# Attention set up during the projection, the next block's first loads reordered, and an add moved to VectorE

**Profiler page.** The page is one execution under the profiler, slowest core; times in us unless marked ns, Lnnn a source line. Parts: engine busy times, 40 slices in busy tenths (PEclk is TensorE's granted clock), DMA queues, the critical chain, the costliest instruction groups (busy, mean ns, idle before and its releaser), DMA issues. The chain is left out here.

```text
span 6844.3 us, 128548 instructions
## 1 busy us (share of the span) xinstructions
PE 6033.9 (88%) x48057; PEld 4327.1 (63%) x48057; DVE 5830.6 (85%) x4437; ACT 5875.1 (86%) x5994; POOL 143.6 (2%) x217
## 2 busy tenths in 40 slices
PE   7499999999999999999999999999999999935555
PEld 4366666666666666666666666666666666624554
DVE  5299889998899889988998899889988888858886
ACT  1199999999999999999999999999999999932222
POOL 0000000000000000000000000000000000000110
PEclk9799999999999999999999999999999999967777
DMA  7422212221222112211221122112221111122220
GB/s 267 163 70 77 61 48 63 80 63 46 61 78 71 46 55 77 77 48 47 79 80 46 49 73 79 55 46 69 79 61 47 47 46 47 46 65 58 59 59 21
DMA packets 469581, 463.10 MB, mean 68 GB/s; under 512 B 163637, under 2 KB 351957, under 8 KB 467865
## 3 DMA queue, kind: packets, MB, share of 16 engines
q1 hardware_dynamic: 463512, 448.56, 21.6%
q0 software_dynamic: 5376, 5.30, 0.3%
HBM read 291.45 MB, written 162.14 MB: 66 GB/s over the span
## 5 line engine op out<-in xcount | busy, mean ns | idle before, releaser
L659 ACT ACTIVATE a_wave<-a_ps_turn 128x1024 f32<-128x1024 f32 x5120 | 4901.9, 1355 | 66.5 <-PE a_ps_turn L593 66.1
L593 PE MATMUL a_ps_turn<-a_q_r,a_k_r 64*128 64x512 f32 x20480 | 3382.7, 397 | 357.7 <-ACT a_wave L659 278.7
L676 DVE SCALAR_TENSOR_TENSOR a_weight<-a_wave,a_head_c,a_weight 128x2048 f32<-128x2048 f32 x1536 | 3613.1, 2352 | 81.2 <-DVE a_weight L676 0.5
L593 PE MATMUL a_ps_turn<-a_q_r,a_rounder 64*128 64x512 f32 x20480 | 3237.0, 391 | 5.0 <-issue 5.0
L593 PEld LDWEIGHTS a_ps_turn<-a_q_r,a_k_r 64*128 64x128 f32 x20480 | 1950.8, 184 | 1503.7 <-ACT a_wave L659 824.0
L593 PEld LDWEIGHTS a_ps_turn<-a_q_r,a_rounder 64*128 64x128 f32 x20480 | 1978.2, 185 | 242.4 <-issue 9.0
L676 DVE SCALAR_TENSOR_TENSOR a_weight<-a_wave,a_head_c 128x2048 f32<-128x2048 f32 x512 | 1203.4, 2350 | 558.6 <-ACT a_wave L659 558.6
L653 ACT ACTIVATE a_weight<-a_weight,a_head_c 128x2048 f32<-128x2048 f32 x512 | 1177.5, 2300 | 36.2 <-issue 30.9
L613 PE MATMUL a_ps_out<-a_weight,a_v_r 128*32 128x512 f32 x4096 | 546.3, 605 | 8.4 <-ACT a_weight L653 6.8
L613 PEld LDWEIGHTS a_ps_out<-a_weight,a_v_r 128*32 128x32 f32 x4096 | 80.6, 108 | 195.0 <-issue 184.4
L572 POOL COPY a_head_c<-a_table 128x5 f32 (+1 forms) x128 | 52.6, 411 | 5622.1 <-ACT a_weight L653 5622.0
(11 more groups left out here) (238 smaller groups left out, 2019.7 us busy)
## 6 DMA issues: line engine op xcount, KB each, us to landing
a_q_r<-qs_d SPq DMA_DIRECT2D x256, 320.0 KB
qs_d<-a_q_hl SPq DMA_DIRECT2D x224, 320.0 KB, 5.1
a_k_r<-k_d SPq DMA_DIRECT2D x512, 128.0 KB
a_q_r<-qs_d SPq DMA_DIRECT2D x256, 160.0 KB
k_d<-p_k_hl SPq DMA_DIRECT2D x8, 4096.0 KB, 12.8
a_k_r<-k_d SPq DMA_DIRECT2D x512, 64.0 KB
o_d<-a_out SPq DMA_DIRECT2D x512, 34.0 KB
num<-o_d SPq DMA_DIRECT2D x32, 512.0 KB
```

The source lines that it names most:

```text
L593: last = nc.tensor.matmul(ps_turn[slot_of(r, s, f)][:, half, :], exact(w(rows[half])), exact(q_r[rows[half], k, f, :]), start=(i == 0), st ...
L659: nc.scalar.activation(wave[:, s // 2 % 2, f, s % 2, :], ps_turn[slot_of(r, s, f)][:].rearrange("p a b -> p (a b)"), ACT.Sin, scale=TURN_I ...
L676: return v.scalar_tensor_tensor(both(weight[:, i, :, :]), both(wave[:, i % 2, f, :, :]), head_c[:, k, f:f + 1], to, ALU.mult, ALU.add)
```

**Starting point.**

| what | value |
| --- | --- |
| median of 3 runs | 6848.12 us |
| profiled execution, its own time | 6846.15 us |
| its span | 6844.3 us |
| busy share TensorE / VectorE / ScalarE / GpSimd | 88% / 85% / 86% / 2% |
| k_d store, 4096 KB: median from issue to landing | 12.8 us |
| sine, 128x1024, x5120: mean of one | 1355 ns |
| GpSimd's add of beta, 128x2048, x8: median of one | 4516 ns |

**Computes.**

```python
def attn(x, Wq, bq, Wk, bk, Wv, bv, Wo, bo, alpha, phi, temperature, gamma, beta):   # B, L, D = 8, 1024, 256; H = 16
    q, k, v = heads(x @ Wq.T + bq), heads(x @ Wk.T + bk), heads(x @ Wv.T + bv)
    sim = einsum('bhid,bhjd->bhij', q, k) / sqrt(hd) / (abs(temperature)[0] + 0.1)
    scores = sum_f alpha[:, f] * sin(TWO_PI * sim / FREQS[f] + phi[:, f])              # 5 frequencies
    w = sigmoid(scores); w = w / (sum(w, -1) + 1e-10)
    out = merge(einsum('bhij,bhjd->bhid', w, v)) @ Wo.T + bo
    return layernorm(out) * gamma + beta
x = layernorm(x + attn(x, ...))
x = layernorm(x + ffn(x, ...))     # a routed block: 127 tokens of each batch get attention and an MLP, the rest pass
```

**Modification.** Attention's buffers and semaphores that live across both blocks are made first (`Shared`). In the projection's block GpSimd clears them, SyncE loads table, phases and constant rows into them, VectorE makes the phase rows, and SyncE loads head 0 between the stores of batches 6 and 7. The attention's SyncE and ScalarE then wait for the projection's stores themselves. VectorE adds beta to x in the projection once TensorE has turned it, the sum is stored to `xb_d`, and the load of x for batch b+2 comes after that store. The routed block reads `xb_d`, issues batch 0's inputs ahead of the constants, and counts six weight loads on a semaphore of their own.

```diff
+    def all_kept(self, eng):
+        eng.wait_ge(self.whole_kept, 16 * (B + 1))
+        eng.wait_ge(self.k_kept, 16 * (B + 1))
+        eng.wait_ge(self.v_kept, 16 * (B + 1))
+        eng.wait_ge(self.tot_kept, 16)
...
-                def keep(b, split=False):
+                def keep(b, k, more, split=False):
+                    sp.wait_ge(x_added, b + 1)
+                    sp.dma_start(xb_d[b, :, :, :], x_in[:, k, :, :]).then_inc(x_kept, 16)
                     sp.wait_ge(q_ready, b + 1)
...
+                    if more:
+                        sp.wait_ge(x_kept, 16 * (b + 1))
+                        load(b + 2, k)
                     sp.wait_ge(k_split, b + 2)
...
                 for b in range(2):
-                    sp.wait_ge(x_turned, b + 2)
-                    load(b + 2, b)
-                    keep(b, b == 0)
+                    keep(b, b, True, b == 0)
+                    if b == 0:
+                        sp.wait_ge(phase_step, 2)
+                        sp.dma_start(ph_d.rearrange("i h f l -> (h f) i l"), phase_rows[:]).then_inc(phase_kept, 16)
+                sp.wait_ge(cleared, 10)
...   (24 small copies of constant rows into rounder, k_r and q_r; before 16, in the attention's block)
-                keep(B - 2)
-                keep(B - 1)
+                keep(B - 2, 0, False)
...
+                sh.load_qk(sp, 0, 0, 0, 0, qs_d, k_d, ph_d)
+                sh.load_v(sp, 0, 0, 0, v_d)
+                keep(B - 1, 1, False)
                 sp.wait_ge(tot_ready, 1)
                 sp.dma_start(vs_d[:, :, :], v_tot[:]).then_inc(tot_kept, 16)
-                for f in range(NF):
-                    sp.wait_ge(q_kept[f], 16 * (KC + 1))
-                sp.wait_ge(whole_kept, 16 * (B + 1))
-                sp.wait_ge(k_kept, 16 * (B + 1))
-                sp.wait_ge(v_kept, 16 * B + 16)
-                sp.wait_ge(tot_kept, 16)
+                sp.wait_ge(x_kept, 16 * B)
...   (VectorE, projection)
                 def body(b, split):
+                    dve.wait_ge(x_turned, b + 2)
+                    nc.vector.tensor_tensor(x_in[:, b % 2, :, :], x_in[:, b % 2, :, :], beta_row[:].unsqueeze(1).broadcast_to([P, LT, D]),
+                                            ALU.add).then_inc(x_added, 1)
                     dve.wait_ge(q_summed, b + 1)
...
                 body(0, True)
-                with dve.Fori(1, B, 1) as b:
+                dve.wait_ge(sh.table_in, 48)
+                for i in range(2):
+                    nc.vector.tensor_copy(phase_rows[:, i, :].bitcast(F32R),
+                                          phase[:, i:i + 1].broadcast_to([H * NF, HALF])).then_inc(phase_step, 1)
+                for b in range(1, B):
                     body(b, False)
...   (attention: SyncE, then ScalarE)
-                load(0, 0)
+                sh.all_kept(sp)
...
-                act.wait_ge(setup, 1)
-                nc.scalar.activation(warm[:, 1:2], warm[:, 0:1], ACT.Silu)
+                sh.all_kept(act)
...   (routed block: SyncE, GpSimd, TensorE)
+                sp.sem_inc(S["dense_stored"], 16)
+                fetch(0)
                 load(woa_in[:], wo_a.rearrange("(m p) i -> p m i", p=P))
...
-                    load(wqkv[:, :, n * D:(n + 1) * D], w.rearrange("(c p) n -> p c n", p=P))
-                load(wo_sb[:], wo.rearrange("(c p) n -> p c n", p=P))
+                    load_w(wqkv[:, :, n * D:(n + 1) * D], w.rearrange("(c p) n -> p c n", p=P))
+                load_w(wo_sb[:], wo.rearrange("(c p) n -> p c n", p=P))
...
-                        pool.wait_ge(S["in_loaded"], 112 * front + 112)
-                        nc.gpsimd.tensor_tensor(x_in[:], x_in[:], rows[:, 2, :].unsqueeze(1).broadcast_to([P, LT, D]),
-                                                ALU.add).then_inc(S["xb_ready"], 1)
...
                         ready("hn_drawn")
+                        pe.wait_ge(weights_in, 16 * WEIGHT_LOADS)
```

More of the change, by code:

```diff
@@ L74, in wait_pos, with __init__, load_qk, load_v @@
         eng.wait_ge(sem, value)
-def project_qkv(nc, x, wq, bq, wk, bk, wv, bv, temperature, alpha, phi, q_d, qs_d, k_d, v_d, vs_d, tab_d):
+class Shared:
+    def __init__(self, nc, ctx):
+        sb = lambda n, shape: ctx.enter_context(nc.sbuf_tensor(n, shape, FP32))
+        sem = lambda n: ctx.enter_context(nc.semaphore(n))
+        self.q_r = sb("a_q_r", [P, 2, NF, HALF])
+        self.k_r = sb("a_k_r", [P, 2, 2, L])
+        self.v_r = sb("a_v_r", [P, 2, LT, VP])
+        self.rounder = sb("a_rounder", [P, 2, P])
+        self.table = sb("a_table", [P, H, NF])
+        self.rate = sb("a_rate", [P, KC, NF])
+        self.head_c = sb("a_head_c", [P, 2, NF])
+        self.warm = sb("a_warm", [P, 2])
+        self.qk_loaded = [sem("qk_loaded0"), sem("qk_loaded1")]
+        self.v_loaded = [sem("v_loaded0"), sem("v_loaded1")]
+        self.table_in, self.rate_in, self.fixed_in = sem("table_in"), sem("a_rate_in"), sem("a_fixed_in")
+        self.cleared, self.const_ready = sem("a_cleared"), sem("const_ready")
+        self.whole_kept, self.k_kept, self.v_kept, self.tot_kept = sem("whole_kept"), sem("k_kept"), sem("v_kept"), sem("tot_kept")
+    def all_kept(self, eng):
[3 more added lines that the diff above has]
+        eng.wait_ge(self.tot_kept, 16)
+    def load_qk(self, sp, g, k, b, j, qs_d, k_d, ph_d):
+        q_r, k_r = self.q_r, self.k_r
+        halved = lambda half: slice(half * HALF, (half + 1) * HALF)
+        to_q = lambda row, count, src: sp.dma_start(q_r[row:row + count, k, :, :], src).then_inc(self.qk_loaded[k], 16)
+        to_k = lambda row, count, i, src: sp.dma_start(k_r[row:row + count, k, i, :], src).then_inc(self.qk_loaded[k], 16)
+        dims = slice(j * HD, (j + 1) * HD)
+        for n in range(2):
+            for i in range(2):
+                to_k(64 * n, 2 * HD, i, k_d[b, 2 * i:2 * i + 2, dims, :])
+                to_k(64 * n + 2 * HD, HD, i, k_d[b, 2 * i, dims, :])
+            to_q(64 * n, 2 * HD, qs_d[b, 0:1, dims, :, halved(n)].broadcast_to([2, HD, NF, HALF]))
+            to_q(64 * n + 2 * HD, HD, qs_d[b, 1, dims, :, halved(n)])
+            to_q(64 * n + 3 * HD, 2, ph_d[:, j:j + 1, :, :].rearrange("i o f l -> i (o f) l"))
+    def load_v(self, sp, k, b, j, v_d):
+        sp.dma_start(self.v_r[:, k, :, 0:HD], v_d[b, :, :, j * HD:(j + 1) * HD]).then_inc(self.v_loaded[k], 16)
@@ L79, in project_qkv @@
+def project_qkv(nc, sh, x, wq, bq, wk, bk, wv, bv, temperature, alpha, phi, beta, q_d, qs_d, k_d, v_d, vs_d, xb_d, tab_d, ph_d):
     with ExitStack() as ctx:
@@ L85, in project_qkv @@
         bias = sb("p_bias", [P, 3, KC])
-        bv_row = sb("p_bv_row", [P, D])
+        bv_row, beta_row = sb("p_bv_row", [P, D]), sb("p_beta_row", [P, D])
         temp = sb("p_temp", [P, 5])
@@ L89, in project_qkv @@
         tab_w = sb("p_tab_w", [H, 8, NF])
-        rate = sb("p_rate", [P, KC, NF])
+        rate, whole_kept, k_kept, v_kept, tot_kept = sh.rate, sh.whole_kept, sh.k_kept, sh.v_kept, sh.tot_kept
+        q_r, k_r, v_r, rounder, rate_in, cleared = sh.q_r, sh.k_r, sh.v_r, sh.rounder, sh.rate_in, sh.cleared
+        phase = sb("p_phase", [H * NF, 2])
+        phase_rows = sb("p_phase_rows", [H * NF, 2, HALF])
+        fixed = sb("p_fixed", [1, 2, HALF])
+        fixed_r = sb("p_fixed_r", [1, 2, P])
+        phase_step, phase_kept = sem("phase_step"), sem("phase_kept")
         x_in = sb("p_x_in", [P, 2, LT, D])
@@ L108, in project_qkv @@
         q_kept = [sem(f"q_kept{f}") for f in range(NF)]
[L109 removed]
         q_step, q_split, k_step, k_split = sem("q_step"), sem("q_split"), sem("k_step"), sem("k_split")
[L111 to L112 removed]
+        tab_in, tab_step, tab_done, tab_kept = sem("tab_in"), sem("tab_step"), sem("tab_done"), sem("tab_kept")
+        x_added, x_kept = sem("x_added"), sem("x_kept")
+        totals, tot_ready = sem("totals"), sem("tot_ready")
         with nc.Block() as block:
@@ L124, in _ @@
                 sp.dma_start(bv_row[:], bv.partition_broadcast(P)).then_inc(b_loaded, 16)
+                sp.dma_start(beta_row[:], beta.partition_broadcast(P)).then_inc(b_loaded, 16)
                 sp.dma_start(temp[:, 0:1], temperature.partition_broadcast(P)).then_inc(b_loaded, 16)
@@ L157, in _ @@
                     sp.dma_start(rate[:, m, :], tab_d[8 * m:8 * m + 8, 1, :].unsqueeze(1).broadcast_to([8, HD, NF])).then_inc(rate_in, 16)
-                for b in range(2):
-                    sp.wait_ge(x_turned, b + 2)
-                    load(b + 2, b)
-                    keep(b, b == 0)
+                sp.dma_start(sh.table[:],
+                             tab_d[:, 0, :].partition_broadcast(P)).then_inc(sh.table_in, 16)
+                for i in range(2):
+                    sp.dma_start(phase[:, i:i + 1], tab_d[:, 2 + i, :].rearrange("h (f o) -> h f o", o=1),
+                                 allow_slow_non_contiguous=True).then_inc(sh.table_in, 16)
@@ new lines, in _ @@
+                for b in range(2):
+                    keep(b, b, True, b == 0)
```

(112 more changed lines are left out.)

14 lines of the change are left out of this document (4 added, 10 removed).

**Outcome.** Change in run time: -0.78%.

The change makes the kernel faster: 6794.97 us (median of 4 runs, 6792.85 to 6797.2) against 6848.21 us (median of 4 runs), 53.2 us less, a ratio of 0.9922 with a 95% interval of 0.9905 to 0.9939. The profiled execution is the longest of the four: 6797.2 us, span 6795.4 us, 48.9 us less than the span before.

What follows compares the result with a forecast made beforehand. ScalarE and TensorE were taken as nearly full inside attention and left alone, so the gain lies at the two seams: 58 - 5 (projection) + 14 + 9 = 76 us, 6848 to 6772 us, range 6754 to 6792.

Steps and rivals of the forecast that it cites:

- first seam: Between projection and attention: constants already there, head 0 loaded early, first sine from 335.6 to 277, minus 58 us.
- second seam: Before the routed block: inputs first, six weight loads out of the wait, den starts at 6078.5, minus 14 us.
- The queue: SyncE before attention: head 0's loads hold it about 22 us, last k store at 263 to 265, landing about 277.
- The projection: Beta add hidden in steady batches; in batch 1 add, phase rows and batch 2's later x load cost plus 5 us.
- The danger that the prediction named as the strongest: Projection: x loads behind stores delay every batch some 10 us, seams give only 70, near 6863 us; slower 0.01.
- Den and beta: Routed block's first two batches: den operations of 4.4 and 5.2 us, while GpSimd adds beta, shrink; minus 9 us.
- Attention: Inside attention ScalarE and TensorE are nearly full and the change leaves their work alone: 0 us difference.

**Why the prediction was too optimistic.**

Forecast were 76 us less, from 6848 to 6772; measured were 53.2 less, 6794.97. The terms of the forecast were 58 us in the first seam (from the projection's last sums to attention's first sine), less 5 us that the projection would take longer, 14 us in the second seam (from attention's last output to the routed block's first den operation) and 9 us by the add of beta taken off GpSimd.

**What made the kernel faster** was forecast in kind. The main cause is the first seam: it takes 36.9 us instead of 82.7. With head 0's loads put behind the last stores it still takes only 49.6, so 33.1 us come without an early load: the loads no longer wait for the last stores to land (11.4 us before) nor for clearing, constant rows and phases (29.8 us before), which run during the projection, while they take 8.5 us longer to issue. Another 12.7 come from loading head 0 in front of those stores. The second seam gives 9.1 us, and taking beta off GpSimd gives the routed block most of its 10.6.

**The step that failed** is the sizing of the first seam together with the projection: 58 less 5, so 53 us, were forecast, and 36.3 were measured (45.9 less 9.5). The prediction put the last k store at 263 to 265, the last landing some 13 us behind it and the first sine at 277, plus 5 us of projection: 282. It was 299.3, 17.3 us later.
- The queue, 12.8 of them. Head 0's loads were to hold SyncE's queue 22 us, the figure they had in an idle seam. In the projection they start at 241.1 instead of about 230, and behind a 4 MB store they hold it 30.5 us. Then batch 7's x, q and v stores still have to be issued, so that k, ready at 268.1, is stored at 280.1: 6.6 us later than forecast, beyond the projection's share. The other 6.2 us are the landing, 19.2 us behind the k store instead of 13, where batch 7's stores leave the queue together. Without the loads the k store went out at 267.7 and the first sine came 12.1 us behind it, at 279.7; with the loads spread behind earlier k stores it came also at 279.7, at 6779.8 us instead of 6795.0.
- The projection, 4.5 of them: it ends 9.5 us later, where 5 was forecast. The prediction followed VectorE's work in batches 1 and 2 and put the start at nothing: GpSimd's clears now run beside VectorE's table arithmetic and hold one 0.22 us operation for 6.8 us, and x is first turned 7.0 us later. With the clears moved behind VectorE's copy of the weights the first sine came 7.0 us earlier (6789.7 us). The add and the phase rows in batch 1, for which the 5 us stood, cost less than that: the v matmuls of batch 1 start 10.5 us late, at 83.05 instead of 72.59, which is 7.0 of the start, 1.0 of slower matmuls in batch 0 and 2.5 of the add and the phase rows (0.4 with the beta part undone). From there on 0.9 us come back.

The danger that the prediction named as the strongest, x loads that make every batch of the projection wait because they now stand behind the stores, did not come: in the changed kernel's trace TensorE waits for no load of x.

The prediction did use the same hold-up where it helps, in the den operation that took 4.40 and 5.23 us beside GpSimd's add of beta. The Trainium skill, SBUF — State Buffer, section "Who interferes with whom", says that VectorE and GpSimd share one pair of ports as an exclusive lock, kept for the whole of an instruction, and that `tensor_scalar` can need it. This case's traces agree: 6.80 us beside the clears, 4.40 and 5.23 beside the add, 0.22 and 0.23 without. The 6.80 us span four clears in a row, though, and not one instruction. It also says that an instruction with two inputs in SBUF isn't held by a GpSimd instruction that only writes; VectorE's add of beta in the run with later clears agrees, with 2.29 us beside them and 2.28 to 2.29 without.

**The second seam** was to give 14 us and gave 9.1. That inputs first are better was right: with them behind the constants and weights again, it took 45.6 us from attention's last output to den instead of 37.9. The miss is the time at which the constants are there: the inputs in front of them push the last one from 20.0 to 26.0 us after the block's first issue, some 4 us more than forecast, and they are now what ends the wait. The 9.1 us are of one pair of profiles: in four runs with the same order the stretch took 37.6 to 41.4 us.

**Den and beta** were right in mechanism and size: 9 us forecast, and the two den operations take 9.2 us less, 0.23 each instead of 4.40 and 5.23. That the routed block from den on is 10.6 us shorter says less, since five runs with the same code there took 741.4 to 747.5 us for it, and the changed kernel's 741.6 is at the low end. With the whole beta part undone the kernel took 6800.9 us, 5.9 more than with it. The add itself is hidden in the projection from batch 2 on (TensorE waits behind it in batch 1 alone), as forecast; but it brings one more 1 MB store ahead of the last k store, which the prediction did not count. Without the beta part the projection ended 2.8 us and the first sine 5.2 us earlier.

**Attention** was to stay as it was and is 7.1 us longer in the profiled execution. 6.1 of them lie at the turns of the loop over six heads in which TensorE and ScalarE work. In GpSimd's timeline one head follows another 44.17 us later; at the 18 turns it is more. Before, the 18 turns cost 47.4 us beyond that; in the changed kernel's profiled execution 53.5; in the six experiments 46.9, 46.2, 49.8, 47.7, 47.0 and 46.2, with the same attention loops. So the change as such does not bring it; I take it for the spread of single executions, of which the profiled one is the longest of its four. It accounts for some of the distance between 48.9 us by the profiles and 53.2 by the medians.

Sum of the misses in the profiles: 17.3 in the projection and the first seam, 7.1 in attention and 4.9 in the second seam, less 1.6 in the last stretch, make 27.7 us, against 27.1 between the forecast 76 and the 48.9 of the spans (the 58 us of the forecast are 58.6 before rounding).

**What to carry to other kernels.**

Work moved ahead of a stage's end is free only if the queue that carries it is free too: loads can hold the issuing queue for much longer than their bytes suggest (the 15 loads of one head, 1.8 MB, for 22.0 to 30.5 us, where the 4 MB store ahead of them took 0.37 us to issue), and whatever is issued behind them (here the stores that everything waits for) pays. Put them in small groups behind earlier stores, where the queue has slack: here that gave 15.2 us. And before giving idle GpSimd work to do early, look at what VectorE does in the same microseconds: one short operation on the critical chain can wait for all of it.

**What the runs showed that was not expected.**

- The hold-up outlasts an instruction. GpSimd's four large clears follow one another from 1.50 to 10.02, and VectorE's operation that was issued at 3.28 ended at 10.08: it didn't get its turn between them. In the kernel before, a den operation issued at 6169.75, ahead of GpSimd's add at 6170.38, also ended only with that add, 5.23 us later.
- The same 15 loads took 22.0 us to issue in an idle seam and 30.5 behind a 4 MB store; one 1 MB store behind them took 5.83 us to issue, where the same store took 0.34 us in a quiet batch.
- A turn of the loop over six heads costs 1.5 to 4.8 us beyond the 44.17 us of a head, and the same turn differs between kernels with the same loop. One such turn, in GpSimd's timeline of the changed kernel (first fence) and of the one in which GpSimd clears later (second); the turn lies between the two rows:

```profile
2759.03 0.19 POOL L610 COPY a_head_c<-a_table 128x5 f32 x1 [43.97 <-ACT a_weight L687]
2807.72 2.34 POOL L610 COPY a_head_c<-a_table 128x5 f32 x1 [48.50 <-ACT a_weight L687]
```

```profile
2751.06 0.19 POOL L611 COPY a_head_c<-a_table 128x5 f32 x1 [43.99 <-ACT a_weight L688]
2798.00 0.19 POOL L611 COPY a_head_c<-a_table 128x5 f32 x1 [46.74 <-ACT a_weight L688]
```

The first takes 48.69 us from start to start, the second 46.94. The Trainium skill, Runtime: NRT & Kernel Launch, section "Instruction fetch mechanics", says that a taken branch to code outside the fetched window stalls the engine until that code is there. The place of the extra time agrees with it; no run here tells it apart from other causes.
